# The mixes of an attention layer as two column tiles, and two remainders taken from PSUM

### What does this kernel compute?

```python
def step(carry, inp):
    C, n = carry
    qt, kt, vt, it, ft = inp
    C = ft[:, :, None, None] * C + it[:, :, None, None] * (vt[..., :, None] * kt[..., None, :])
    n = ft[..., None] * n + it[..., None] * kt
    ht = jnp.einsum('bhde,bhe->bhd', C, qt)
    denom = jnp.maximum(jnp.abs(jnp.einsum('bhd,bhd->bh', n, qt)), 1.0)[..., None]
    return ((C, n), ht / denom)
...
q, k, v = h @ wq, h @ wk, h @ wv            # h is the normalised input, per head of 16
x = x + y @ wo
x = x + silu(h2 @ w_gate) * (h2 @ w_up) @ w_down
...
x = x + 0.5 * ffn(layernorm(x))             # ahead of the layer, and again behind it
x = x + attn(layernorm(x))
x = x + 0.5 * ffn(layernorm(x))
```

### Which lines change?

In `M_` the product of a head, 128 tokens wide, is split into two products of 64 tokens, which write to the lower and the upper 64 partitions of the bank. In VectorE's `G_` the remainder of the FFN's transposed input is taken from the bank `G` instead of the fp32 copy `x32`, and in its `A_` the first remainder of the queries is taken from the banks `S` instead of `q32`. The waits that go with it change: the transposes that overwrite these banks wait for the subtraction, where they waited for the copy. The strings in `ORDER` are new on all five engines; they hold the same steps in another order.

```diff
 ORDER = {
     "PE": """
-        3G 2U G 5U 2V G V G 3U G V U G U V U V 3U V U V 3U V U V G 2U 2A G U 2A V 2A V 2A G 4A G U A 3U 2A 2V U G 3U V G U V G 3U G 2V U 2S Y U 2M 2S V 2M 2S
+        2G U G U G 2U 2V G 4U 2V G 3U G V 2U G V 3U V U V 2U G U V U V G 2U 2A V G 4A G 2U 2A V 4A 2U 2A V A G 3U V U V 3U V G 2U V G V U Y 2U G V 2S 2U M 2S
...
@@ -823,12 +823,10 @@
                     for h in range(2):
                         to = xT_l[:, r.i % 2, h].rearrange("p c t -> p (c t)")
                         hi = xT_h[:, r.i % 2, h].rearrange("p c t -> p (c t)").bitcast(F32)
+                        dve.wait_ge(g_hi, 2 * r.i + h + 1)
                         if r.ffn:
                             dve.wait_ge(g_x32, 2 * r.k + h + 1)
-                            v.tensor_tensor(to, x32[:, h].rearrange("p c t -> p (c t)"), hi, ALU.subtract).then_inc(g_lo, 1)
-                        else:
-                            dve.wait_ge(g_hi, 2 * r.i + h + 1)
-                            v.tensor_tensor(to, G[:], hi, ALU.subtract).then_inc(g_lo, 1)
+                        v.tensor_tensor(to, G[:], hi, ALU.subtract).then_inc(g_lo, 1)
                         yield
                     if r.ffn:
                         k = r.k
@@ -890,7 +888,7 @@
                     for m in range(DC):
                         dve.wait_ge(a_pa, 2 * DC * b + m + 1)
                         dve.wait_ge(a_tr, DC * (b + 1))
-                        v.tensor_tensor(r1[:, m], q32[:, m], pa[0][:, m], ALU.subtract).then_inc(a_r1, 1)
+                        v.tensor_tensor(r1[:, m], S[m][:], pa[0][:, m], ALU.subtract).then_inc(a_r1, 1)
                         yield
                     for j in range(TILES):
                         dve.wait_ge(a_k32, TILES * b + j + 1)
@@ -1088,8 +1086,6 @@
                             pe.wait_ge(g_ul, r.k)
                             if r.i == 0:
                                 pe.wait_ge(s_ident, 16)
-                        elif r.ffn:
-                            pe.wait_ge(g_x32, 2 * r.k + 1)
                         else:
                             pe.wait_ge(g_lo, 2 * r.i + 1)
                         for c in range(DC):
@@ -1099,7 +1095,7 @@
                         done.then_inc(g_tr, 1)
                         yield
                     if r.ffn:
-                        pe.wait_ge(g_x32, 2 * (r.k + 1))
+                        pe.wait_ge(g_lo, 2 * (r.i + 1))
                         if r.k == 0:
                             pe.wait_ge(s_route, n_route)
                         for j in range(TILES):
@@ -1147,7 +1143,7 @@
                         yield
                     for m in range(DC):
                         pe.wait_ge(a_k32, TILES * (b + 1))
-                        pe.wait_ge(a_pa, 2 * DC * b + m + 1)
+                        pe.wait_ge(a_r1, 2 * DC * b + m + 1)
                         for j in range(TILES):
                             done = nc.tensor.transpose(S[m][:, j * P:(j + 1) * P], k32[:, j, m * P:(m + 1) * P], ident[:])
                         done.then_inc(a_kT, 1)
@@ -1199,10 +1195,14 @@
                                 pe.wait_ge(a_y, TILES * b + j)
                             else:
                                 pe.wait_ge(a_vp, TILES * (b + 1))
+
                         for i in range(QUAD):
                             h = QUAD * g + i
-                            done = nc.tensor.matmul(M[:, h * HV:(h + 1) * HV], pt[:, u % 2, i * P:(i + 1) * P], vp[:, j, h],
-                                                    start=h == 0, stop=opens(b, j), skip_group_check=True)
+                            for q in range(2):
+                                half = slice(q * P // 2, (q + 1) * P // 2)
+                                done = nc.tensor.matmul(M[half, h * HV:(h + 1) * HV],
+                                                        pt[:, u % 2, i * P + q * P // 2:i * P + (q + 1) * P // 2], vp[:, j, h],
+                                                        start=h == 0, stop=opens(b, j), skip_group_check=True)
                         done.then_inc(a_O, 1)
                         yield
                         if g == NQ - 1 and not opens(b, j):
```

More of the change, by code:

```diff
@@ L76 @@
     "PE": """
-        3G 2U G 5U 2V G V G 3U G V U G U V U V 3U V U V 3U V U V G 2U 2A G U 2A V 2A V 2A G 4A G U A 3U 2A 2V U G 3U V G U V G 3U G 2V U 2S Y U 2M 2S V 2M 2S
-        U S U S U M V Y M U Y 2U M V Y V 2M 2S 3U M Y V M Y 2S 3U V 2U V U V M Y S 2U 2M 2S V U S U M Y 2M Y M Y M V Y 2A U Y U A V A G 2A G 3U V A V A U 4A
-        2U A V 2A 4U V U V 2U V Y 3U 2V 2S U 2M 2S M V 2M 2S Y 2M G Y G 2S Y G 3M S G Y S U M Y M 2S 3U V U 2M V U Y M 2S 2U Y V M S Y V 2M S 3U 2M V Y 2A U Y
-        U A V A G 2A G 3U 2V 2A U 4A U 3A 2U V 3U V G V G U G U V G 3U V 2S Y U V M 2S U M U 2M V G S Y S 2U M V M G Y 2S U G M V Y S 2M G U S 2U M V Y M S 2U
@@ L81 @@
[L81 to L88, removed]
@@ L89 @@
-        2U G U V G V U G 3U 2V 5U 2V 3U V 3U V U V U V 3U V 4U 3V""",
-    "DVE": """
[L91 to L102, removed]
@@ L103 @@
-    "ACT": """
[L104 to L109, removed]
+        2G U G U G 2U 2V G 4U 2V G 3U G V 2U G V 3U V U V 2U G U V U V G 2U 2A V G 4A G 2U 2A V 4A 2U 2A V A G 3U V U V 3U V G 2U V G V U Y 2U G V 2S 2U M 2S
@@ new lines @@
+        M S V M S M S 3U M Y V M Y S V U M U Y 2M V 2S Y 3U M S Y V M S 3U V U V 3U V U M S V M Y M 2S 2U M Y V M Y S M Y U 2M A V Y A U Y 4A G 3U V G V 2A U
+        4A U 3A 2U V 2U V 2U V 4U 2V 2S Y V M 2S M S M S 2M S G M Y G M Y S U M G Y 2M 2S G Y 3U V M S Y V M S U M 3U V S V U M Y M S 2U Y U V M 2S M Y V 3M
+        2A U Y U A Y V 3A U G U G U V 2A U 4A U V 3A 4U V U V G U G 2U V U G U V 2S Y V G M 2S M 2U M V M 2S 2U Y U G M 2V G S M Y S G 4U G V M Y S V 2M S 3U
+        M V Y S M S Y 3U V M V S Y 2M 2S 3U M Y S M V Y M Y 2M 2A 2U Y A V Y 3A 2U G V U G 2A V 4A U 3A 3U V U V 3U V U V 3U V 3U 2V 2S Y U M S U M V S M S U
@@ new lines @@
+        G 2M 2S 2U G U V G V M Y G M S Y M S 2U Y V M G M S 2U M V G Y S M S M Y S G 2U Y U G 2V 2M S U S M Y 2U M V S M Y 2M 2A 2U Y A V Y 3A 2U G V 2A 3U V
+        G 3A V 2A U 2A 3U V U V 3U V 2U V U V Y 3U V U V 2S 2U M 2S M V M 2S M U S U M Y S M V Y 3U V G M Y S U M G M V S U G Y S M U V G U M Y S 3U V M Y S V
+        2M 2S 3U V G V M Y S M U G Y M Y 2U G V M A G M A 3U Y 2V A Y 3A U G 3U V A V A G U 4A 2U 2A V A 3U V U V 3U V 2U V U V Y 3U V U V 2S 2U M 2S M V M 2S
+        2M U S U M Y S M V Y U G M 2U G M V G Y M 2S 2U V G U Y U V M S Y U V M 2S M 2U M V Y M S 3U V G M V M 2S Y U G M Y M 2A G M 2A G Y 3U Y V 2A U V 2A G
@@ new lines @@
+        U 4A V 3A 4U V U V G 3U V U V 3U 2V Y U 2S 2U M V S M 2S M 2U M V S M Y S U M S Y V M 3U Y V 2M U 2S Y U M S Y V U M S U M U V U S V U Y U 2M S U V U
+        Y M S U M V S Y M V M 2A Y M 2A Y G Y 2A G 2A U G 4A G A U 2A U V G 2U G U V U V 3U V U Y V 3U V 2S V M 2S M S M S 2M U S M Y 2U M V Y S 3U M V Y S 2M
+        S 2U M Y S V M Y S U V 3U V U M S U M Y M S V Y M S V Y M S 3M 2Y 2G 4U G U V G U V G U V G 4U 2V 4U V U 2V U G 3U V G V U G 3U G 2V 4U V U V 3U V U V
+        3U V U V 3U V U V 3U 2V""",
@@ new lines @@
+    "DVE": """
+        H 4G H G H G H G 6H G 2H G 2R 2G H G 2H R G R 4H R G R A H G R 3H 2G H R G H R G H G R A R A R G A R G 2A G 4A R G A G A G A G R 5A G R 4A 3R G D 2R G
+        D R 2D G R Y 2A G 2P R A 2P D R P D Y R P R Y D Y P G D P Y R Y D Y P R D P Y G 4R D R P 2D 2P R D 2Y R P D Y P D Y P G Y R Y A Y A Y 2G 2A R G R 2A G
+        R 4A R 4A R 6A 4R 3D 2R G R D 4R 2P Y A R G P G P D G P Y D G P Y D G P Y D P G 2Y 2G D R P Y R D P Y D G P 2R D P R 2D 2Y R 2P R Y 2D 2P Y G Y 2A Y R
+        Y A 2G A G R 2A G 2R 4A R 4A R 5A R G A R G R 2G D 2R G R D R D R G D 2R G P R P 3G P R G P Y D G Y P R D R P G Y A G Y D G R P D 2R G P Y G 2D Y P R
+        P Y D Y R P R G 2D P R Y P D Y P D R P Y D P Y G 2Y 2A R Y A Y 2G A R G 2A R G 3A R 9A R 2A 3R D 2R D R 2D 4R A 2R P G R P G P G R Y D G 2P D R D G R
+        Y R G P D G R P Y 3G Y G R P G Y 2D P Y R G P D P Y G Y D G 2R P G Y 2G D R P Y 2D P R P Y D P Y G Y 2A R Y A Y 2G A R 3A R G 3A 2R G 8A R 2A 2R 2D 2R
+        D R D Y 2R A 2R P R P R 2P 2D P Y R P R Y 2G Y G R D G P D 2R P R G Y D R G Y P R D G R P Y 2G R D Y P 2D 2R G P G Y P D G R Y R P D G Y P D Y G P Y R
+        G R A 4G Y 2R A 2Y A 2G A R 2A R G A R 2A G 5A R 4A R 2A 2R 2D 2R D R D Y 2R A 2R P R P R 2P 2D P G Y R G P G R Y D G P Y R D G P G 2R D R G R Y R Y P
+        G R G R Y D P Y D P R D G P R G 2D G Y R Y P R P D G P Y D P G Y 2A G Y A G Y R A Y 5G 2R 5A R 9A 2R G R A G R D R A 3D 3R Y A 2P R P D 2P R D Y D 2P
+        Y R Y 2D R P Y 2R Y R P Y D R P Y D R P 2R D 2R P R G Y D R Y R P D R P Y D R P D Y P R 2G 2A G 2Y A Y A Y G 2A G 4A G 3A G 2A 5G R 2A G R G R 3D R D
+        2R Y 2R 4P D P Y D P Y 3R Y D R P G D R P R Y D Y P D R P R 2Y G 4R D R P D R P D R 2Y P D Y P D R P Y D G P 3Y 7G R G 3R G R G R G 2R G R G 7R 3G R G
+        R G R G 2R G 13R""",
@@ new lines @@
+    "ACT": """
```

(16 more changed lines are left out.)

### What does the profiler show before the change?

The page is one execution under the profiler, slowest core; times in us unless marked ns, Lnnn a source line. Parts: engine busy times, 40 slices in busy tenths (PEclk is TensorE's granted clock), DMA queues, the critical chain, the costliest instruction groups (busy, mean ns, idle before and its releaser), DMA issues. The chain is left out here.

```text
span 1062.9 us, 21798 instructions
## 1 busy us (share of the span) xinstructions
PE 997.4 (94%) x8200; PEld 967.2 (91%) x8200; DVE 710.8 (67%) x1452; ACT 351.6 (33%) x700; POOL 314.6 (30%) x333
## 2 busy tenths in 40 slices
PE   4989899989998999999999999898999996999998
PEld 3989899989998999898999899898999996999998
DVE  6858477577667875688567884678666765676532
ACT  5563113422153215232423135212531144113431
POOL 1122213252145213342214333234330435124310
PEclk9999699987999999999999999999999997999999
DMA  7116420543044513541165204450255124510000
GB/s 263 58 31 152 119 51 12 146 105 91 31 125 106 131 31 82 159 110 50 32 159 136 66 11 105 121 158 18 54 130 150 51 58 125 145 55 2 1 11 31
DMA packets 125774, 92.26 MB, mean 87 GB/s; under 512 B 57540, under 2 KB 106244, under 8 KB 125670
## 3 DMA queue, kind: packets, MB, share of 16 engines
q1 hardware_dynamic: 125670, 90.86, 31.9%
HBM read 73.53 MB, written 17.30 MB: 85 GB/s over the span
## 5 line engine op out<-in xcount | busy, mean ns | idle before, releaser
L929 DVE TENSOR_TENSOR_SCAN dm<-dm,ident 128x512 f32<-128x512 f32 x128 | 162.1, 1281 | 13.6 <-DMA dm<-f_scratch 13.6
L994 PE MATMUL bank<-wo_hi,r_h 128*128 128x256 f32 x512 | 151.0, 295 | 10.9 <-DVE r_l L767 8.5
L582 ACT ACTIVATE r_h<-bank 128x512 fp32r<-128x512 f32 x128 | 76.6, 601 | 247.5 <-PE bank L1029 244.5
L994 PE MATMUL bank<-xT_hi,wi_hi 128*128 128x256 f32 x512 | 148.6, 290 | 1.4 <-DVE r_l L767 1.4
L995 PE MATMUL bank<-xT_hi,wi_lo 128*128 128x256 f32 x512 | 145.4, 284 | 0.0
L996 PE MATMUL bank<-xT_lo,wi_hi 128*128 128x256 f32 x512 | 145.3, 284 | 0.0
L996 PE MATMUL bank<-wo_lo,r_h 128*128 128x256 f32 x512 | 144.6, 282 | 0.0
L995 PE MATMUL bank<-wo_hi,r_l 128*128 128x256 f32 x512 | 144.5, 282 | 0.0
L522 POOL TENSOR_TENSOR wv<-vp,dm 128x68 f32<-128x68 f32 x128 | 57.9, 457 | 271.9 <-DVE dm L929 149.0
L1204 PEld LDWEIGHTS bank<-vp,pt 128*128 128x128 f32 x1024 | 130.2, 201 | 3.8 <-DVE pt L942 2.9
L1204 PE MATMUL bank<-vp,pt 128*128 128x17 f32 x1024 | 130.3, 263 | 2.0 <-DVE pt L942 1.6
(11 more groups left out here) (159 smaller groups left out, 2254.0 us busy)
## 6 DMA issues: line engine op xcount, KB each, us to landing
dm<-f_scratch SPq DMA_DIRECT2D x128, 256.0 KB, 3.6
arena<-parts_scratch SPq DMA_DIRECT2D x72, 128.0 KB, 3.3
arena<-parts_scratch SPq DMA_DIRECT2D x24, 256.0 KB, 4.7
x<-in_x SPq DMA_DIRECT2D x16, 256.0 KB, 4.3
parts_scratch<-pa SPq DMA_DIRECT2D x32, 128.0 KB
parts_scratch<-pb SPq DMA_DIRECT2D x32, 128.0 KB
parts_scratch<-pc SPq DMA_DIRECT2D x32, 128.0 KB
cumE<-c_scratch SPq DMA_DIRECT2D x16, 256.0 KB
```

Source lines behind the costliest of these rows:

```text
L582: nc.scalar.activation(r_h[:, n].rearrange("p a t -> p (a t)"), U[use % 2][:], ACT.Relu).then_inc(f_rh, 1)
L929: v.tensor_tensor_scan(dm[:, g], dm[:, g], ident4[:], 0.0, ALU.mult, ALU.add).then_inc(a_D, 1)
L994: nc.tensor.matmul(dst, lh, rh, start=first, stop=False, **more)
```

### How fast was the old version?

| what | value |
|---|---|
| time, median of 3 runs | 1063.58 us (1059.11 to 1064.15) |
| the profiled execution: time / span | 1064.73 us / 1062.9 us |
| TensorE busy / VectorE busy | 94% / 67% |
| ScalarE busy / GpSimd busy | 33% / 30% |
| mean granted TensorE clock | 0.971 |

### Did it help?

The edit saved 4.2% of the run time.

| what | before | after |
|---|---|---|
| time, median of 4 runs | 1062.57 us (1059.11 to 1064.15) | 1017.22 us (1017.00 to 1018.14) |
| ratio, 95% interval | | 0.958 (0.955 to 0.961) |
| span of the profiled execution | 1062.9 us | 1015.6 us |
| TensorE busy | 997.4 us | 959.7 us |
| mean granted TensorE clock | 0.971 | 0.983 |

What follows compares the result with a forecast made beforehand. The prediction took TensorE to bound the kernel and summed 1063.6 - 45 (relief in the mixes) + 7 (idle time) = 1026 us. Its range was 1003 to 1070 us, with a 0.75 chance of being faster by over 0.5%.

Steps and rivals of the forecast that it cites:

- TensorE is the bound, so its savings come off the end: Whole kernel: TensorE busy 997.4 of 1062.9 us, VectorE at 67%; TensorE savings largely shorten the run, VectorE savings do not.
- The load of fp32 weights sets the pace, and two column tiles load side by side: Mixes of the heads: loads, not 17 streamed columns, explain 107 ns each; a pair of halves takes 54 ns instead.
- 45 us of relief: Mixes on TensorE: the saving counted from the column tiles, less than the full 54 us because instructions would be unusually dense.
- Its limit, 54 us: Mixes on TensorE: 55 us instead of 109 if load time goes with columns and both tiles load side by side.
- The remainders cost the same from PSUM as from SBUF: VectorE's subtractions: 687 against 690 ns at the median, so no gain or loss was counted for their new source.
- The redrawn order as a cover for new waits, 0 to 3 us of loss: Transposes now wait for the remainders; the new order of steps can hide this, at a cost of 0 to 3 us.
- 7 us given back as idle time: TensorE: 7 us of the relief returns as idle time, since the VectorE and ScalarE chains it waits for do not shorten.

### Why was the prediction right on the time and wrong on where it comes from?

The kernel became 45 us faster, 1062.6 to 1017.2 us, and the gain has three causes of similar size: the column tiles, the new order of steps and the remainders from PSUM. With the mixes whole again, order and remainders kept, it took 1036.6 us (ratio to before 0.973, against 0.958 of the whole change): about 16 us for the tiles. With the new order alone it took 1047.3 us (ratio 0.985, 0.979 to 0.992): about 16 us for the order. The step from there to 0.973 is the remainders: about 13 us, and about 8 us measured the other way, by taking them back out of the whole change (4 us between single runs at like clocks, 1022.62 us at 0.978 and 1018.14 us at 0.976). The parts taken from ratios are good to 6 to 9 us each.

The granted clock is in these numbers, as it rose from 0.971 to 0.983 between the two profiled executions. Single runs at like clocks give much the same for the whole: 1061.32 us at 0.975 before, 1018.14 us at 0.976 after, 43 us. The tiles alone on the old kernel are the exception: 25 us by the ratio, but 12 to 13 us at a like clock.

- **TensorE is the bound, so its savings come off the end.** Right: it stayed at 94% of the span, with 37.7 us less busy time.
- **The load of fp32 weights sets the pace, and two column tiles load side by side.** Right, and shown. With the same halves given tile by tile, so that neighbours load the same tile, a unit of 16 took 0.83 us instead of 0.58 and the kernel 1048.0 us. Within one tile a half comes each 58 ns, where a whole one takes 112 ns; with the tiles in turn two halves start 7 ns apart, and such a pair comes each 59 ns. The Trainium skill, page "TensorEngine Tiling (Array Packing)", section "Key Properties", says that different tiles can execute weight loads and matmuls in parallel; this pair of runs agrees.
- **45 us of relief.** This is the step that failed most: the term was almost three times too large. Its limit, 54 us, supposed 27 ns an instruction and was cut for density alone. The density came nearly as supposed: 29 ns within a unit, and a unit of 16 right behind another one saves 0.42 us, which would be 54 us for 128. What was missing is a cost at the ends of every run of halves, which no row of the kernel before could show, for it had no column tiles. Nearly every unit stands alone among whole products. From the last part of a large product before it to the second part behind it such a unit takes 1.01 us, where it took 1.13: 0.12 us saved, 0.30 us lost at the ends; times 128 the saving is 15 us. The Trainium skill, page "TensorEngine Tiling (Array Packing)", section "Key Properties", has "Mode switching requires drain", and the trace agrees with a pause at the change of mode: 0.21 us from the last part of a product to the first of a unit, where whole ones have 0.12 us.
- **The remainders cost the same from PSUM as from SBUF.** Wrong: this step failed by reading the median. The median was 690 against 687 ns, but the mean of the two SBUF forms was 991 and 1028 ns, since 15 of the 48 started within a GpSimd operation, such as an addition of 2.4 us, and ended 0.55 us behind it. From PSUM none of 64 took over 693 ns, though 22 started within one. That is 15 us of VectorE, of which by these runs 4 to 13 us reached the end. The longest of 2584 ns stood beside the median in the row that was read.
- **The redrawn order as a cover for new waits, 0 to 3 us of loss.** Wrong: it was worth about 16 us by itself, even without anything that it could hide.
- **7 us given back as idle time.** Wrong for the whole change: TensorE's idle time fell from 65.5 to 55.9 us of the span instead of rising. With the tiles alone on the old order it did rise, by 7 us to 72.5 us; it is with the new order that it fell.

The forecast of 1026 us came near by luck: one term that was about 30 us too large stood in for two gains set to nothing, of about 16 and 13 us. What the order changes is only partly seen. In the kernel with the new order alone TensorE's busy time is 990.1 of 1049.0 us, so idle time fell by 6.6 us and busy time by 7.3 us, with the same instructions. Of these two waits of TensorE in the kernel before, the first is gone in that run and the second is down to 0.9 us (us in total, times, longest):

```profile
PE bank L1232 <- POOL wv L522: 6.3, 5, 3.0
...
PE bank L994 <- POOL r_l L483: 3.1, 5, 1.0
```

Another wait grew there, from 1.5 us before to this:

```profile
PE bank L994 <- DVE gm L776: 6.5, 7, 2.6
```

Which moves of steps are behind it stays open.

### What carries over to other kernels?

Where fp32 weights with few streamed columns bind TensorE, halves that go to two column tiles in turn cut the time per product; give neighbours different tiles, and put as many such products in a row as possible. Here a run of them lost 0.30 us at its ends and a pair of halves saved 112 - 59 = 53 ns, so by these numbers (an estimate) six instructions, three fp32 products, only pay for the change. When two forms of an operation are compared, take the mean and the longest, not the median, and look at what another engine does during the long ones. A change that comes with a redrawn order must have the order costed by itself before its gain is put down to the rest.

### What did the runs show of the hardware?

- Instructions of fp32 products with weights of 64 columns started one each 58 ns in one column tile. When the tile alternated between products they started in pairs, 7 ns apart, a pair each 59 ns. Whole ones of 128 columns came at 112 ns.
- A unit of 16 halves added 0.47 us behind another one and took 0.58 us by itself; of 8 whole ones it is 0.89 and 0.81 us.
- Going from whole products to column tiles took 0.21 us from start to start in every kernel with tiles, and 0.12 us in every kernel with whole mixes (medians of over 50 places each).
- Of 48 VectorE subtractions with both inputs in SBUF the 15 long ones all started within a GpSimd operation and ended 0.55 us behind it. Of 64 with one input in PSUM, 22 started within a GpSimd operation, and all kept to 0.69 us.
- The granted clock moves the time of a bound TensorE: before, runs took 1055.87 us at 0.977 and 1065.11 us at 0.968 on one chip. Two stretches of 10 us, first of the kernel before and then of the one with the new order alone (us, busy us and instructions of PE, PEld, DVE, ACT and POOL, granted clock, DMA share, GB/s):

```profile
110.00:120.00 10.00, 9.35 (x48) 9.38 (x49) 6.18 (x9) 2.66 (x5) 2.10 (x4) 0.50 0.38 103
```

```profile
110.00:120.00 10.00, 10.00 (x100) 9.99 (x100) 8.40 (x16) 3.65 (x7) 0.61 (x2) 1.00 0.84 209
```

Both read as 9.35 us or more of busy time, but the first has 1.2 GHz and 48 instructions, the second 2.4 GHz and 100 (not the same ones, as the order differs). In the kernel before, TensorE was busy only 6.93 of the 10 us ahead of that stretch:

```profile
100.00:110.00 10.00, 6.93 (x58) 6.13 (x57) 5.57 (x19) 1.34 (x3) 4.76 (x5) 0.99 0.48 108
```

That this stretch follows on idle time is seen; that the time of one was the cause of a given gain is not shown.
